# The scan's decay factors in PSUM, other banks for its heads and convolutions, and an earlier start of the next stage's indices

**Profile.** The page is one execution under the profiler, slowest core; times in us unless marked ns, Lnnn a source line. Parts: engine busy times, 40 slices in busy tenths (PEclk is TensorE's granted clock), DMA queues, the critical chain, the costliest instruction groups (busy, mean ns, idle before and its releaser), DMA issues.

```text
span 32319.5 us, 279615 instructions
## 1 busy us (share of the span) xinstructions
PE 23254.3 (72%) x94224; PEld 15006.0 (46%) x94224; DVE 22473.6 (70%) x31704; ACT 11891.9 (37%) x20322; POOL 24340.2 (75%) x21172
## 2 busy tenths in 40 slices
PE   5577778777777778777777787778777777774444
PEld 4444454444544454445444554445444544443433
DVE  1288877887688868885888778876888688841211
ACT  1144444443444434443444444434444444420000
POOL 6777777777777777776877777777777777757767
PEclk7788888888888888888888888889888887886666
DMA  2212121121212222122121211212112221121221
GB/s 73 71 49 56 48 69 56 55 57 51 68 50 57 57 62 59 48 59 70 46 59 47 71 55 53 59 51 67 50 55 57 62 60 46 53 66 54 62 56 52
DMA packets 2410601, 1854.05 MB, mean 57 GB/s; under 512 B 1686546, under 2 KB 2045508, under 8 KB 2409164
## 3 DMA queue, kind: packets, MB, share of 16 engines
q0 software_dynamic: 677376, 1388.62, 14.3%
q1 hardware_dynamic: 1731788, 447.55, 6.2%
HBM read 1569.35 MB, written 265.21 MB: 57 GB/s over the span
## 4 chain that ended last, share of the span: by engine, by line
POOL 69%; issue 19%; PE 7%; DVE 2%; ACT 1%; DMA 1%; SPq 1%; POOLq 0%; DVEq 0%; ACTq 0%
POOL d_g L690 69%; PE d_p L961 2%; PE d_pr L1109 1%; SPq L589 1%; DVE l_wk L1229 1%; PE l_pm L996 1%; PE l_pc L1074 0%; DVE d_g L1264 0%; PE l_acc L947 0%; PE d_pr L1163 0%; DMA d_g<-table,d_idx 0%; DVE l_wk L1251 0%; DMA l_wk<-mid 0%; PE l_pm L1035 0%; PE d_pr L1123 0%
## 5 line engine op out<-in xcount | busy, mean ns | idle before, releaser
L690 POOL DMA_INDIRECT d_g<-table,d_idx x21168 | 24339.9, 1150 | 7937.3 <-issue 6433.7
L961 PE MATMUL d_p<-d_g,c_ident 128*128 128x128 f32 x43200 | 7028.0, 336 | 4293.1 <-DVE d_g L1264 4291.4
L961 PEld LDWEIGHTS d_p<-d_g,c_ident 128*128 128x128 f32 x43200 | 6751.0, 248 | 5125.9 <-DVE d_g L1264 4112.6
L947 PE MATMUL l_acc<-l_wk,c_ident 128*128 128x448 f32 x14336 | 7159.1, 628 | 0.1
L1264 DVE TENSOR_TENSOR d_g<-d_g,d_wt 128x1536 f32<-128x1536 f32 x1776 | 3116.5, 1755 | 5686.5 <-DMA d_g<-table,d_idx 5683.0
L1229 DVE TENSOR_TENSOR_SCAN l_wk<-l_wk,l_carry 128x448 f32<-128x448 f32 x6144 | 6717.3, 1134 | 0.0
L723 ACT ACTIVATE l_carry<-l_wk 128x2 f32<-128x2 f32 x3584 | 735.1, 205 | 10722.8 <-DVE l_wk L1229 10718.7
L1219 DVE TENSOR_TENSOR l_wk<-l_wk,l_pb 128x896 f32<-128x896 f32 x3584 | 3865.6, 1079 | 1057.6 <-PE l_pb L917 1048.5
L733 ACT ACTIVATE l_wk<-l_wk,l_a 128x448 f32<-128x448 f32 x7168 | 4361.9, 656 | 14.4 <-DVE l_wk L1293 0.6
L917 PE MATMUL l_pc<-l_spl,c_sel 96*128 96x448 bf16 x3584 | 1397.9, 390 | 3801.0 <-DVE l_wk L1251 3790.4
L947 PEld LDWEIGHTS l_acc<-l_wk,c_ident 128*128 128x128 f32 x14336 | 3102.3, 217 | 1801.0 <-issue 1691.9
(11 more groups left out here) (174 smaller groups left out, 20773.2 us busy)
## 6 DMA issues: line engine op xcount, KB each, us to landing
d_g<-table,d_idx POOLq DMA_INDIRECT x21168
table<-d_pst SPq DMA_DIRECT2D x2376, 64.0 KB
hd<-d_hst SPq DMA_DIRECT2D x168, 224.0 KB
d_htc<-hd SPq DMA_DIRECT2D x144, 256.0 KB
d_xin<-mid SPq DMA_DIRECT2D x112, 224.0 KB, 3.0
mid<-d_xo SPq DMA_DIRECT2D x192, 128.0 KB
d_xres<-mid SPq DMA_DIRECT2D x192, 128.0 KB
d_xin<-in_x SPq DMA_DIRECT2D x56, 224.0 KB, 3.4
```

The lines of the kernel that those rows point to most:

```text
L690: e.indirect_dma_start(out=m.g[Q % SLOTS][:, j, :], out_offset=None, in_=m.table[k % 2], in_offset=bass.IndirectOffsetOnAxis(ap=m.idx[G % ...
L947: ins = e.matmul(m.acc[:, h, 0:448], m.ident[:, :], m.hb[x % 4][:, h, :], start=(n == 0), stop=(n == 15))
L961: ins = e.matmul(m.p0[:, t % 2 * 128:t % 2 * 128 + 32 * w], m.ident[:, :], m.g[Q % SLOTS][:, w * p:w * p + w, 32 * r:32 * r + 32], start=( ...
```

**Starting point.**

- median of 3 runs: 32325.57 us
- profiled execution: own time, span: 32321.49 us, 32319.5 us
- GpSimd busy: 24340.2 us (75%)
- TensorE busy: 23254.3 us (72%)
- VectorE busy: 22473.6 us (70%)
- ScalarE busy: 11891.9 us (37%)
- gathers idle, "issue": 6433.7 us, 21,111 times, longest 0.3 us
- gathers idle for d_idx (VectorE L1456): 1301.1 us, 24 times, longest 207.3 us
- gathers idle for d_p (TensorE L961): 202.2 us, 32 times
- weighing idle for the gathers' data (VectorE L1264): 5683.0 us, 1,125 times
- carry idle for the scan (ScalarE L723 for VectorE L1229): 10718.7 us, 2,838 times
- granted TensorE clock, mean: 0.83

**Computes.**

```python
# layers 0, 2, 3: four groups of 32 channels, nine points each
samp = bilinear_sample(img, iy, ix, Hin, Win)            # four gathered neighbours, weighted
y = einsum('nghwpc,nhwgp->nhwgc', samp, mask_sm)
...
# layer 1: 256 channels, 16 states, 4 directions, 3136 steps
dt = softplus(einsum('bkrl,kdr->bkdl', dts, dt_projs_w) + dt_projs_b)
def step(h, t):
    h = h * exp(dt_t[..., None] * A) + (dt_t * u_t)[..., None] * B_t
    y = einsum('bkdn,bkn->bkd', h, C_t)
```

**Patch.** dA becomes the 448 columns of l_pm, written half by half: the exp of a half waits for the scan that read the half before it. The scans of a step are set apart, with the next multiplication by B between them. The heads and the convolutions move from l_pm to r[1], where the tables and the index preparation also work, in fewer ticks than before (9 instead of 13 for a head, 3 instead of 4 for a half of a convolution); the planner keeps the users of r[1] apart. A head's rows are copied out of PSUM by ScalarE, and VectorE subtracts them in SBUF. The preparation of the next stage's first indices (`pr`) may start in the last four tiles of a stage, and its step that writes the indices may go in ahead of the last tile.

```diff
-        self.dt, self.dtu, self.dA, self.hb = wk[1:3], wk[3:5], wk[5:8], wk[8:12]
+        self.dt, self.dtu, self.hb = wk[1:3], wk[3:5], wk[8:12]
+        self.dA = self.pm[:, 0:448]
...
 # scalar_program, kind "s"
-            for q in ((sig + 1, sig + 2) if sig == -1 else (sig + 2,)):
-                if q < NSTEP:
...
-                    for h in range(2):
-                        ins = e.activation(m.dA[(NSTEP * i + q) % 3][:, h, :], m.dt[P % 2][:, h, :], ACT.Exp,
-                                           scale=m.aa[:, kd, h, n:n + 1])
-                    ins.then_inc(s["dA"], 1)
+            for q, h in ((sig, 1), (sig + 1, 0)):
+                if 0 <= q < NSTEP:
+                    x = NSTEP * i + q
...
+                    if 2 * x + h:
+                        e.wait_ge(s["sh"], 2 * x + h)
+                    e.activation(m.dA, m.dt[P % 2][:, h, :], ACT.Exp, scale=m.aa[:, kd, h, n:n + 1]).then_inc(s["dA"], 1)
...
 # vector_program, kind "s"
-                for h in range(2):
-                    ini = 0.0 if c == (6 if kd >= 2 else 0) else m.carry[:, h, n:n + 1]
-                    ins = e.tensor_tensor_scan(m.hb[S % 4][:, h, way], m.dA[S % 3][:, h, way], m.hb[S % 4][:, h, way], ini,
-                                               ALU.mult, ALU.add)
-                ins.then_inc(s["sc"], 1)
...
+            for h in range(2):
+                if 0 <= sig < NSTEP:
...
+                    e.wait_ge(s["dA"], 2 * S + h + 1)
                     ini = 0.0 if c == (6 if kd >= 2 else 0) else m.carry[:, h, n:n + 1]
+                    e.tensor_tensor_scan(m.hb[S % 4][:, h, way], m.dA[:, way], m.hb[S % 4][:, h, way], ini,
+                                         ALU.mult, ALU.add).then_inc(s["sh"], 1)
+                if h == 0 and sig + 1 < NSTEP:
...
+                    e.tensor_tensor(m.hb[x % 4][:, :, :], m.dtu[P % 2][:, :, :], bc(m.pb[:, 0:448], 1, 2),
+                                    ALU.mult).then_inc(s["f_pb"], 1)
...
 # vector_program, kind "h"
-                e.tensor_tensor(m.bcd[0:32, :], m.pm[0:32, 0:448], m.spl[P % 2][0:32, :], ALU.subtract).then_inc(s["f_pm"], 1)
...
+                e.tensor_tensor(m.bcd[0:32, :], m.bcd[0:32, :], m.spl[P % 2][0:32, :], ALU.subtract).then_inc(s["dv"], 1)
...
 # Planner.stage_tick
+            if not self.in_use and x[0] != "al" and not self.clear(list(self.bank)):
+                break
...
+        if self.prep and self.prep[0][0][3] == 6 and self.held(self.prep[0][0][1]):
+            return
...
 # Planner.run
+                if t == NT - 1 and self.begun_prep > k:
+                    if self.prep and self.prep[0][0][3] == 6:
+                        self.put(*self.prep.popleft()[0])
+                        self.prep_at = self.tick
...
+                if t >= NT - 4 and k + 1 < len(order) and self.begun_prep <= k:
+                    if not (self.ahead or self.bank or self.loads or self.prep):
+                        self.start_prep(k + 1, 0)
```

More of the change, by code:

```diff
@@ L2 @@
 from concourse import mybir
+import itertools
 from collections import deque
@@ L63, in after_scan @@
             first = {3: [0], 4: [1], 5: [2], 6: [3], 7: [4, 5], 8: [6]}.get(step, [])
-            rows += [[("p", i + 1, c, m) for m in range(8)] for c in first]
+            rows += [[("p", i + 1, c, 0)] + [None] * (2 + x) + [("p", i + 1, c, m) for m in range(1, 8)]
+                     for x, c in enumerate(first)]
         for m in range(11):
-            if tick := [x[m] for x in rows if m < len(x)]:
+            if tick := [x[m] for x in rows if m < len(x) and x[m]]:
                 ticks.append((0.5, tick))
@@ L76, in vss_ticks @@
             for h in range(2):
-                out += [(0.5, [("c", i, c, h, part)]) for part in range(4)]
-        out += [(0.3, [("h", i, 0, m)]) for m in range(13)]
+                out += [(0.5, [("c", i, c, h, part)]) for part in range(3)]
+        out += [(0.3, [("h", i, 0, m)]) for m in range(9)]
         for sig in range(-1, NSTEP + 2):
@@ L82, in vss_ticks @@
             if 0 <= sig < NSTEP:
[L83 to L86, removed]
+                if 2 <= q <= 10 and j + 1 < len(PIECES):
+                    tick.append(("h", i, j + 1, q - 2))
+                if j + 2 < 7 and 8 <= q <= 13:
+                    tick.append(("c", i, j + 2, (q - 8) // 3, (q - 8) % 3))
             out.append((1.0, tick))
@@ L91, in vss_ticks, with takes_r1 @@
     return out
+def takes_r1(item):
+    return item[0] == "c" or item[0] == "h" and item[3] < 3
 CHAIN = [0, 2, 0, 1, 1, 1, 1, 0, 0, 2, 0, 2, 0, 2, 0, 1, 1, 1, 1, 0, 0]
@@ L110, in __init__ @@
         self.stages, self.pairs, self.chunks = set(), set(), set()
-        self.copy, self.begun = None, -1
-        self.at, self.fetch, self.normed = -1, 0, 0
+        self.copy, self.begun, self.weighed = None, -1, (-1, NT - 1, 9)
+        self.scans_bank, self.in_use, self.hurry = False, False, False
+        self.at, self.fetch, self.normed, self.begun_prep = -1, 0, 0, -1
         self.run()
@@ L125, in there, with clear @@
         return (self.order.index((2, i)), min(12, (448 * c + 447) // 256)) in self.pairs
+    def clear(self, use):
+        ticks = list(itertools.islice(self.ticks, sum(x[1] for x in use[1:])))
+        ticks = itertools.takewhile(lambda x: x[1][0][0] != "need" or x[1][0][1] in self.stages, ticks)
+        return not self.scans_bank and not any(takes_r1(x) for _, items in ticks for x in items)
     def scan_tick(self):
+        self.scans_bank = False
         while self.ticks and self.ticks[0][1][0][0] == "need":
@@ L132, in scan_tick @@
         if not self.ticks:
+            return 0.0
+        items = self.ticks[0][1]
+        self.scans_bank = any(takes_r1(x) for x in items)
+        if self.scans_bank and self.bank and self.in_use:
             return 0.0
@@ L154, in stage_tick @@
                     self.bank += [self.prep.popleft() for _ in range(3)]
-                    self.prep_at, self.bank_at = self.tick, self.tick - 9
             elif self.ahead and self.open(self.ahead[0]):
                 self.bank += self.ahead.popleft()
-                self.bank_at = self.tick - 9
-        while self.bank and self.tick - self.bank_at >= self.bank[0][1]:
-            x = self.bank.popleft()[0]
+        while self.bank:
+            x, lag = self.bank[0]
+            if self.tick - self.bank_at < (min(1, lag) if self.hurry else lag):
+                break
+            if not self.in_use and x[0] != "al" and not self.clear(list(self.bank)):
+                break
+            self.bank.popleft()
             self.put(*x)
+            self.in_use = x[0] != "al" and bool(self.bank)
             self.bank_at = self.tick
@@ L221, in start_ahead, with held @@
         for c in range(7):
-            self.ahead.append([(("ax", k, c, 0), 2), (("ax", k, c, 1), 2)])
+            self.ahead.append([(("ax", k, c, 0), 1), (("ax", k, c, 1), 0)])
             for x in ([c - 1] if c else []) + ([6] if c == 6 else []):
-                self.ahead.append([(("ac", k, x, part), (0, 1, 1, 2)[part]) for part in range(4)])
+                self.ahead.append([(("ac", k, x, part), 1) for part in range(3)])
             while tables and tables[0][1] <= c:
                 i = tables.popleft()[0]
-                self.ahead.append([(("at", k, i, 0), 0), (("at", k, i, 1), 2)])
+                self.ahead.append([(("at", k, i, 0), 2), (("at", k, i, 1), 0)])
     def start_prep(self, k, g):
         self.prep += [(("pr", k, g, m), PREP[m]) for m in range(12)]
+        self.begun_prep = k
+    def held(self, k):
+        return self.prep[0][0][2] == 0 and self.weighed < (k - 1, NT - 2, 2)
     def drain(self, until):
-        still = 0
+        still, self.hurry = 0, True
         while not until() and still < 14:
@@ L240, in drain @@
             still = still + 1 if len(self.plan) == size else 0
+        self.hurry = False
     def run(self):
@@ L276, in run @@
                 self.drain(lambda: not self.ahead and not self.bank and not self.loads)
-                if not any(x[0] == "pr" and x[1] == k + 1 for x in self.plan[-4000:]) and not self.prep:
+                if self.begun_prep <= k:
                     self.start_prep(k + 1, 0)
@@ L315, in bank_uses @@
     if kind == "c" and item[4] == 0:
-        return [("pm", ("cv", item[1], item[2], item[3]))]
-    if kind == "h":
+        return [("r1", ("cv", item[1], item[2], item[3]))]
+    if kind == "h" and item[3] < 3:
         _, i, j, m = item
[L319 to L324, removed]
+        return [("r1", (("hx", "h0", "h1")[m], 28 * i + j))]
     if kind == "s":
@@ L590, in sync_program @@
                                     ).then_inc(s[f"tab{T % 2}"], 16)
-        elif kind == "ac" and item[3] == 3:
+        elif kind == "ac" and item[3] == 2:
             _, k, c, _ = item
@@ L722, in scalar_program @@
                 end = 0 if kd >= 2 else 447
+                e.wait_ge(s["sh"], 2 * S)
```

(105 more changed lines are left out.)

35 lines of the change are left out of this document (18 added, 17 removed).

**Estimate beforehand.** The prediction took GpSimd's gathers, stretched by scans with SBUF-only operands, to bound the kernel. From 32.3 ms it took 2.8 for gathers and 0.4 for early indices, added 0.5 given back: 29.6 ms, range 28,400 to 31,000 us.

**After the run.** The edit cost 3.9% of the run time.

The changed kernel takes 33579.36 us (median of 8 runs, 33563.15 to 33598.95) against 32312.16 us for the kernel before on the same chip: a ratio of 1.0393, with a 95% interval of 1.0382 to 1.0404. It is slower by about 1.27 ms, where 2.7 ms less were forecast. Its profiled execution took 33573.25 us, with a span of 33571.3 us.

The account below looks back on a forecast made before the run.

Parts of the forecast that it names:

- What bounds the kernel: GpSimd's 21,168 gathers set the pace; scans with all operands in SBUF stretch them, 1.69 us against 0.94 beside a PSUM-reading multiplication.
- The gathers' term: GpSimd's gathers before the end stretch: some 18,800 fall from a mean of 1.17 to 1.02 us, 2.8 ms less.
- The early indices: GpSimd's 1301 us of waiting for d_idx: starting the next stage's indices early was credited 0.4 ms less.
- What is given back: Scans wait for ScalarE's exps through one half-step dA buffer; multiplications cover most of each exp, so 0.5 ms is added.
- the way to a slower result: About 2 us waiting for ScalarE in each of 3,584 scan steps: total about 33.7 ms; slower by over 0.2% had chance 0.07.
- VectorE's little slack: Where scans run, VectorE is busy 1343.58 of 1600 us; the same work in some 1,400 us leaves little slack.

**Why the prediction was wrong.**

**What bounds the kernel: right.** The gathers set the pace of the kernel before, and scans with two SBUF inputs stretched them. The Trainium skill's "GPSIMD Engine Reference", section "Specifications", says that GpSimd's SBUF interfaces are shared with VectorE and contend with its instructions that have two SBUF inputs. By that rule the gathers should shorten, and the traces agree: with nothing but one operand of the scan in another memory, one half buffer in SBUF or in PSUM, their mean is 1187 or 1033 ns, and a gather that begins inside a scan takes 1.44 or 0.95 us on average.

**The gathers' term: right.** About 1.02 us for a gather beside scans and 2.8 ms less in all were forecast; 1.037 us in one such stretch and 2471 us less of GpSimd's busy time were measured.

**The early indices: wrong as a term of this sum.** A credit of 0.4 ms was forecast for starting the next stage's indices earlier, and GpSimd's wait for the indices grew by 228 us. One wait of 469 us stands where the order of the plan runs 58 scan steps between two stages. With dA back in three SBUF buffers the whole wait was 498 us shorter than before the change, which fits the credit; but no run took the early start away alone, so what it is worth stays open.

**What is given back: the step that failed.** The prediction took 0.5 ms for the single half buffer, because the multiplications "cover most of each exp". They did cover most: 5,734 of 7,168 halves did not wait for ScalarE. But the other 1,434 waited 3.2 us each, 4561 us of VectorE, which did not wait for the exps before; the handing over cost 2475 us of time instead of 500. VectorE weighed later, slots of the gathers' buffer came free later, and GpSimd's wait for them grew from 202 to 3867 us, which is more than the 2471 us that the gathers had given.

The prediction had named this wait as the way to a slower result, but had it at another price: about 2 us in each scan step would bring 33.7 ms. It came to 4561/3584 = 1.3 us, for which that working gives about 31.1 ms, and the kernel took 33.6. The working laid VectorE's instructions end to end; in the trace VectorE also stands idle 2424 us for the gathers' data, and the two engines wait for each other in turn.

**The main cause, shown:** the scans' wait for ScalarE. With the same PSUM operand but no wait for the exps (the factors left constant, the exps written to three SBUF buffers) the kernel took 31104 us, 0.962 of the kernel before; with the wait, 33579 us, 1.039. The wait costs 2475 us and turns a gain of 1.2 ms into a loss of 1.27 ms. With one half buffer in SBUF the scans waited 4652 us too, so the wait comes with the depth of the buffer, not with the memory. With the wait TensorE's mean granted clock was lower as well, 0.804 against 0.835, and TensorE was busy 874 us longer; as the wait is what was changed, this is part of what it brings, and how much of the 2475 us it makes was not isolated.

**Why the exps were late.** An exp takes 0.64 us and the multiplication over it 1.06 us; that is not what failed. In the trace an exp comes behind whatever stands ahead of it in ScalarE's program, and ahead of a late one stood, among others, a head's or a convolution's activation that was itself waiting for TensorE. Three buffers had hidden this: the exps of a step were issued two steps ahead of its scans. A part of the change that the prediction gave no price, the heads and convolutions in fewer ticks, helped to bring this about: it put ScalarE's activation into the same tick as the matmul that it reads, where the kernel before had left a tick between them. When only these activations were put behind the exps of the next scan step, ScalarE's two waits for the heads fell from 3457 to 1152 us, the scans' wait from 4561 to 2645 us, and the kernel took 31713 us, 0.981 of the kernel before. So the change could have been faster with one more change of order. What makes the rest of the scans' wait was not tried; in the trace ScalarE spends it on table loads of 1.28 us, on waits for TensorE in the deformable layers' work, on other activations and on the exps themselves.

**Where the forecast was still too hopeful.** Even without any wait for the exps the kernel took 31.1 ms, 2.0 ms over what the forecast comes to without its 0.5 ms for the half buffer. Of these, 1.2 ms are GpSimd's waits for free slots (1377 us, against 202 before), 0.6 ms gathers that gave 2242 us instead of 2.8 ms, and 0.3 ms the indices. In that run VectorE also waits 1945 us for ScalarE's copies of the carry, against 2.7 us before; these copies stand in the same program behind the same work, and no buffer gives them a lead. The prediction's remark on VectorE's little slack was right, but neither was priced; how the 1377 us divide between ScalarE's late carries and the faster gathers was not isolated.

**What to carry to other kernels.**

A deep buffer between two engines does more than cover the producer's own duration: it hides everything else that stands in the producer's order. Before cutting the depth, read what the producer itself waits for (the producer's rows in the view of waits), not only how long its instruction takes. The deep buffer hides this only for what it holds: with the exps' wait gone, the consumer waited 1.9 ms for another result of the same producer, the unbuffered carry. Where a shallow buffer is wanted for its place, put work that waits for a third engine behind the instruction that the consumer needs next.

**What the runs showed of the hardware.**

The scan costs the same with its factor in PSUM (1143 ns) and in SBUF (1143 ns in the same order of instructions), so on VectorE the operand's place was free; on GpSimd the gathers' mean went from 1187 to 1033 ns. An exp took 637 ns when it wrote a half into PSUM and 667 ns when it wrote it into SBUF. Not foreseen by the prediction: with two SBUF inputs, two scans set apart by a multiplication stretch the gathers more (1195 ns on average) than the same two in a row (1165 ns). The granted TensorE clock, as a mean, was 0.83 before, 0.804 in the changed kernel, and 0.827 once ScalarE's order was mended; its 128x448 matmuls into l_acc took 628, 689 and 665 ns in these three, so the mean clock alone does not tell their length.
